# Attention normalised through VectorE block transpositions, a float32 output projection, and new orders, in a fused cross-attention and mixture-of-experts kernel

## What was changed

The attention is turned over, divided and turned back by VectorE transpositions in blocks of 32x32 (two of 128x512 out of PSUM, two of 128x256), instead of TensorE transpositions with ScalarE copies. The transposed data are not split: the output projection is four float32 matmuls instead of twelve of float32r, with the rows of Wo reordered on the host to fit. The second normalisation goes from VectorE to ScalarE, with the bias from GpSimd; its statistics move one turn later. The one-hot of the experts is made in two operations. In the part by expert, the first expert's rows come in four loads, VectorE normalises half an expert at a time between the outputs, and each scatter waits for its own 128 rows. The orders of the engines' parts in a turn, and the PSUM banks of the small tasks, are new.

```diff
-        av = sb("av", [P, 2, 2, S])
-
-        rec = sb("rec", [P, 2, TC, HH])
-        an = sb("an", [P, TC, D])
-        anT = sb("anT", [P, 2, KC, S], F32R)
+        tr = sb("tr", [P, 2, 2 * S])
+
+        rec = sb("rec", [P, 2, 2, S // 32])
+        an = sb("an", [P, 2, S])
+        anT = sb("anT", [P, 2, S])
+        w_o = sb("w_o", [P, KC, D])
...
-        BANK = {"V": 0, "C1T": 2, "MTb": 1, "R": 0, "C2T": 1, "X2T": 2, "XT": 2,
-                "NT": 1, "K": 0, "L": 2, "MTa": 1, "O": 0, "Q": 1}
+        BANK = {"MTb": 1, "V": 0, "R": 2, "XT": 1, "K": 0, "L": 2, "MTa": 1,
+                "O": 0, "X2T": 1, "Q": 2}
...
+            for t in range(GT):
+                sp.dma_start(g_rows[:, 0, t], slots_v[0, :, t]).then_inc(first_landed[t], 16)
...
+                        wait(pool, x2n_ready, b)
+                        apart(pool)
+                        g.tensor_scalar(rs2[:, 0], mv2[:, :, 1], EPS, None, ALU.add).then_inc(rs2_chain, 1)
+                        g.tensor_scalar(rs2[:, 1], mv2[:, :, 0], -1.0, None, ALU.mult).then_inc(rs2_chain, 1)
+                        pool.wait_ge(rs2_chain, 5 * b + 2)
+                        apart(pool)
+                        g.tensor_tensor(rows[:, s, :, RSTD], rs2[:, 0], expo[:, :], ALU.pow).then_inc(rs2_chain, 1)
+                        pool.wait_ge(rs2_chain, 5 * b + 3)
+                        apart(pool)
+                        g.tensor_tensor(rs2[:, 2], rs2[:, 1], rows[:, s, :, RSTD], ALU.mult).then_inc(rs2_chain, 1)
                         g.tensor_copy(rows[:, s, :, MEAN], mv2[:, :, 0]).then_inc(rs2_chain, 1)
...
-                    if t % 2 == 0:
-                        pool.wait_ge(y_chain, 4 * e + 2 * (t // 2 + 1))
+                    pool.wait_ge(y_chain, 6 * e + 3 * (t // 2) + t % 2 + 2)
...
+                def normalise2(st):
+                    if has(st, i, known):
+                        s = slot_of(slot, st)
+                        act.wait_ge(rs2_chain, 5 * (i + st + 1))
+                        wait(act, made["X2T"], i + st)
+                        for t in range(TC):
+                            r = a.activation(x2n[:, t], rows[:, s, t, 0:D], ACT.Identity,
+                                             scale=rows[:, s, t, RSTD:RSTD + 1], bias=rs2[:, 2, t:t + 1])
+                        r.then_inc(x2n_ready, 1)
...
-                def anT_high(st):
-                    if has(st, i, known):
-                        act.wait_ge(made["NT"], i + st + 1)
-                        wait(act, made["O"], i + st)
-                        flat("NT", anT[:, 0], high["NT"])
...
-                def sums_evac(half, st):
-                    if has(st, i, known):
-                        act.wait_ge(pv_done, QUADS * (i + st) + QUADS // 2 * (half + 1))
-                        wait(act, made["C2T" if half else "C1T"], i + st)
-                        a.activation(av[:, half], CB[:, :].rearrange("p (g t) -> p g t", g=2), ACT.Copy).then_inc(av_ready[half], 1)
...
-                high_part("Q", 2)
                 probabilities(0)
                 probabilities(1)
+                projected("Q", 2)
+                probabilities(2)
+                probabilities(3)
+                negmax_evac(1, 0)
+                normalise1(3)
                 values(0)
-                sums_evac(1, -1)
-                probabilities(2)
-                negmax_evac(1, 0)
-                probabilities(3)
-                normalise1(3)
+                high_part("Q", 2)
                 probabilities(4)
-                x2T_evac(-2)
                 probabilities(5)
+                mid_part("K", 2)
+                xnT_evac(3)
+                probabilities(6)
+                probabilities(7)
                 mid_part("Q", 2)
-                probabilities(6)
-                xnT_evac(3)
-                probabilities(7)
-                anT_high(-1)
-                expert_exp(-3)
                 xnT_high(3)
                 probabilities(8)
                 probabilities(9)
                 projected("K", 3)
+                normalise2(-2)
+                expert_exp(-3)
                 probabilities(10)
+                negmax_evac(0, 1)
                 probabilities(11)
-                negmax_evac(0, 1)
-                sums_evac(0, 0)
+                high_part("K", 3)
                 probabilities(12)
-                high_part("K", 3)
                 probabilities(13)
-                projected("Q", 3)
                 probabilities(14)
                 probabilities(15)
-                mid_part("K", 3)
...
+                def sums_T(half, st):
+
+                    if has(st, i, known):
+                        dve.wait_ge(pv_done, QUADS * (i + st) + QUADS // 2 * (half + 1))
+                        v.transpose(tr[:, half], CB[:, :]).then_inc(tr_ready[half], 1)
+
                 def softmax_rows(half, st):
                     if has(st, i, known):
-                        task, b = ("C2T" if half else "C1T"), i + st
-                        src = bank_of(task)[:, :].rearrange("p (q h e) -> p q h e", q=TC, e=32)
-                        dve.wait_ge(made[task], b + 1)
+                        b = i + st
+                        src = tr[:, half].rearrange("p (g n e) -> p g n e", g=2, e=32)
+                        dve.wait_ge(tr_ready[half], b + 1)
                         v.reciprocal(rec[:, half], src[:, :, :, DEP]).then_inc(rec_done[half], 1)
                         dve.wait_ge(rec_done[half], b + 1)
-                        wait(dve, made["NT"], b)
-                        v.tensor_tensor(an[:, :, half * P:(half + 1) * P].rearrange("p q (h d) -> p q h d", d=DEP),
+                        v.tensor_tensor(an[:, half].rearrange("p (n g d) -> p g n d", g=2, d=DEP),
                                         src[:, :, :, 0:DEP],
-                                        rec[:, half].rearrange("p q (h o) -> p q h o", o=1).to_broadcast([P, TC, HH, DEP]),
-                                        ALU.mult).then_inc(took[task], 1)
-
-                def anT_low(st):
-
-                    if has(st, i, known):
-                        dve.wait_ge(high["NT"], i + st + 1)
-                        v.tensor_tensor(anT[:, 1], bank_of("NT")[:, :].rearrange("p (c t) -> p c t", c=KC),
-                                        anT[:, 0].bitcast(F32), ALU.subtract).then_inc(took["NT"], 1)
+                                        rec[:, half].rearrange("p g (n o) -> p g n o", o=1).to_broadcast([P, 2, S // 32, DEP]),
+                                        ALU.mult).then_inc(an_ready[half], 1)
+
+                def attention_T(half, st):
+
+                    if has(st, i, known):
+                        dve.wait_ge(an_ready[half], i + st + 1)
+                        wait(dve, made["O"], i + st)
+                        v.transpose(anT[:, half], an[:, half]).then_inc(anT_ready[half], 1)
...
-                        v.tensor_tensor(oh[:, :, :], iota8[:, :, :],
-                                        expf[:, :].rearrange("p (q o) -> p q o", o=1).to_broadcast([P, TC, E]), ALU.is_equal
-                                        ).then_inc(route, 1)
+                        for t in range(TC):
+                            r = v.tensor_scalar(oh[:, t], iota8[:, t], expf[:, t:t + 1], None, ALU.is_equal)
+                        r.then_inc(route, 1)
...
                 statistics1(3)
                 maximum(0)
-                normalise2(-2)
+                attention_T(0, -1)
+                statistics2(-2)
                 maximum(1)
                 maximum(2)
-                softmax_rows(0, -1)
+                sums_T(1, -1)
                 maximum(3)
+                softmax_rows(1, -1)
                 maximum(4)
-                softmax_rows(1, -1)
                 maximum(5)
                 top_expert(-3)
                 maximum(6)
                 maximum(7)
+                attention_T(1, -1)
                 one_hot(-3)
-                anT_low(-1)
                 maximum(8)
                 maximum(9)
-                location(-3)
+                sums_T(0, 0)
                 maximum(10)
                 maximum(11)
+                location(-3)
                 residual_sum(-1)
                 maximum(12)
                 maximum(13)
-                statistics2(-1)
+                softmax_rows(0, 0)
                 maximum(14)
                 maximum(15)
...
-            def slots_normed(e):
-                dve.wait_ge(g_landed[e], 16)
+            def slots_normed(e, r):
+                if e and r == 0:
+                    dve.wait_ge(g_landed[e], 16)
                 if e >= 2:
-                    dve.wait_ge(gT_made, 2 * (e - 1))
-                for t in range(GT):
+                    dve.wait_ge(gT_made, 2 * (e - 2) + r + 1)
+                for t in (2 * r, 2 * r + 1):
+                    if e == 0:
+                        dve.wait_ge(first_landed[t], 16)
```

(143 more changed lines are left out.)

11 lines of the change are left out of this document (1 added, 10 removed).

## The program it belongs to

```python
def attention(x, ctx, mask, Wq, bq, Wk, bk, Wv, bv, Wo, bo):      # per batch and head
    q, k, v = x @ Wq + bq, ctx @ Wk + bk, ctx @ Wv + bv
    attn = softmax(q @ k.T / sqrt(16) + mask * -1e9)
    return (attn @ v) @ Wo + bo

def experts(x, wg, W, b):                                          # T = 4096 tokens, E = 8, C = T // E
    probs = softmax(x @ wg)
    idx = argmax(probs)
    mask = one_hot(idx, E)
    locations = cumsum(mask, axis=0) - mask                        # place among the tokens of that expert
    mask = mask * (locations < C)
    gate = sum(probs * mask)
    # token t goes to slot (idx, loc); each expert: rows @ W[e].T + b[e]; back, times gate
    return out

x = x + attention(layernorm(x), ctx, mask, ...)
x = x + experts(layernorm(x), wg, W, b)
```

## Baseline

| | |
|---|---|
| device time, median of 3 runs | 459.09 us (459.03 to 460.13) |
| the profiled execution | 460.94 us, span 459.2 us |
| TensorE matmul busy | 389.9 us, 85% |
| VectorE busy | 337.3 us, 73% |
| ScalarE busy | 294.8 us, 64% |
| GpSimd busy | 293.5 us, 64% |
| mean granted TensorE clock | 0.926 |

### One profiled run, no edit

The page is one execution under the profiler, slowest core; times in us unless marked ns, Lnnn a source line. Parts: engine busy times, 40 slices in busy tenths (PEclk is TensorE's granted clock), DMA queues, the critical chain, the costliest instruction groups (busy, mean ns, idle before and its releaser), DMA issues.

```text
span 459.2 us, 12448 instructions
## 1 busy us (share of the span) xinstructions
PE 389.9 (85%) x3588; PEld 307.5 (67%) x3588; DVE 337.3 (73%) x905; ACT 294.8 (64%) x597; POOL 293.5 (64%) x520
## 2 busy tenths in 40 slices
PE   0555879999999999999999999999999994179940
PEld 0452647778788787877788887878777763168830
DVE  6005646777789998989898998989898756269860
ACT  2524368988889797988879787878766761022200
POOL 3665654856767777777877777777743433417773
PEclk9955879999999999999999999999999998579995
DMA  6399564544446364644545373444552311185221
GB/s 204 94 279 300 194 180 108 168 115 129 142 124 166 107 179 119 173 140 117 154 131 167 100 201 87 138 132 124 154 152 83 96 48 45 36 271 166 101 102 58
DMA packets 59788, 64.12 MB, mean 140 GB/s; under 512 B 6531, under 2 KB 56677, under 8 KB 59618
## 3 DMA queue, kind: packets, MB, share of 16 engines
q1 hardware_dynamic: 54690, 51.01, 39.7%
q0 software_dynamic: 4224, 12.08, 7.4%
q10 hardware_dynamic: 832, 0.53, 0.4%
HBM read 21.59 MB, written 16.93 MB: 84 GB/s over the span
## 4 chain that ended last, share of the span: by engine, by line
PE 69%; DVE 12%; DMA 6%; issue 5%; POOL 3%; SPq 2%; ACT 1%; POOLq 0%; DVEq 0%; ACTq 0%
PE bank L1005 18%; PE bank L1052 13%; PE bank L1036 13%; PE bank L1022 13%; PE bank L996 7%; DVE mx L789 3%; PE bank L1130 2%; DVE g_y L966 2%; DMA ks<-parts 2%; DMA qs<-parts 2%; DVE ks L972 2%; POOL out L586 1%; DMA out<-ks,g_tok 1%; DVE ks L951 1%; SPq L349 1%
## 5 line engine op out<-in xcount | busy, mean ns | idle before, releaser
L789 DVE TENSOR_REDUCE mx<-bank 128x2 f32<-128x512 f32 x256 | 167.4, 686 | 37.9 <-PE bank L1036 34.8
L609 ACT ACTIVATE probs<-bank 128x512 f32<-128x512 f32 x256 | 144.5, 592 | 43.7 <-PE bank L1022 43.6
L1036 PE MATMUL bank<-ks,qs 99*128 99x256 bf16 x512 | 101.5, 281 | 6.0 <-DMA qs<-parts 3.4
L1022 PE MATMUL bank<-qs,ks 102*128 102x256 bf16 x512 | 99.2, 277 | 0.3 <-DMA qs<-nm_rows 0.2
L1052 PE MATMUL bank<-probs,v_sb 128*32 128x256 f32 x1024 | 69.5, 389 | 0.4 <-ACT probs L609 0.4
L1036 PEld LDWEIGHTS bank<-ks,qs 99*128 99x128 bf16 x512 | 46.5, 101 | 27.7 <-DVE mx L789 17.5
L1022 PEld LDWEIGHTS bank<-qs,ks 102*128 102x128 bf16 x512 | 41.7, 98 | 27.3 <-ACT probs L609 13.9
L482 POOL TENSOR_TENSOR qk<-qk,parts 128x512 f32<-128x512 f32 x32 | 37.3, 1166 | 14.4 <-ACT parts L664 14.3
L586 POOL DMA_INDIRECT out<-ks,g_tok x32 | 32.0, 1000 | 22.6 <-DVE ks L972 14.1
L552 POOL DMA_INDIRECT slots_d<-rows,sloti x32 | 33.2, 1038 | 18.4 <-issue 12.8
L1052 PEld LDWEIGHTS bank<-probs,v_sb 128*32 128x32 f32 x1024 | 26.8, 109 | 22.3 <-issue 8.2
(11 more groups left out here) (111 smaller groups left out, 746.0 us busy)
## 6 DMA issues: line engine op xcount, KB each, us to landing
ks<-parts SPq DMA_DIRECT2D x96, 128.0 KB, 2.5
qs<-parts SPq DMA_DIRECT2D x96, 128.0 KB, 2.5
slots_d<-weT POOLq DMA_DIRECT2D x8, 520.0 KB, 7.3
g_rows<-slots_d SPq DMA_DIRECT2D x8, 520.0 KB, 5.3
x_sb<-in_x SPq DMA_DIRECT2D x16, 256.0 KB, 3.4
c_sb<-in_ctx SPq DMA_DIRECT2D x16, 256.0 KB, 3.5
xr<-in_x SPq DMA_DIRECT2D x16, 256.0 KB, 3.1
out<-rows SPq DMA_DIRECT2D x16, 256.0 KB, 2.7
```

The source lines that it names most:

```text
L609: a.activation(probs[:, n % PROBS], P2[n % 2][:, :], ACT.Exp, scale=SCALE).then_inc(exp_done, 1)
L789: v.tensor_reduce(mx[:, h // HH, :, h % HH], P1[h % 2][:, :].rearrange("p (q t) -> p q t", q=TC), AX.X, ALU.max, negate=True).then_inc(max ...
L1022: r = t_.matmul(P2[n % 2][:, j * S:(j + 1) * S], ks[0:KROWS, slot, h, c * P:(c + 1) * P], qs[0:KROWS, slot, h, :], start=True, stop=True)
L1036: r = t_.matmul(P1[h % 2][:, q * S:(q + 1) * S], qs[0:XROW, s, h, q * P:(q + 1) * P], ks[0:XROW, s, h, :], start=True, stop=True)
```

## Expected

TensorE was taken to set the middle turn, with VectorE almost full; 459.1 us less 9 us for some 14 turns and 2 us at the end gave 448.0 us, range 441.5 to 455.5 us.

## Measured

The kernel now needs 3.8% less time.

The kernel takes 441.38 us (median; 439.93 to 445.71) where it took 459.61 us (459.03 to 460.17): 0.962 of the time before, 95% interval 0.955 to 0.969. The profiled execution is 441.2 us with a span of 439.3 us, at a mean granted TensorE clock of 0.931. The forecast was 448.0 us, from 441.5 to 455.5 us, so the median lies 0.1 us under its lower end. Every ratio here compares the executions in the faster of the chip's two states; one of all these executions, of 452.11 us, was in the slower one.

The account below looks back on a forecast made before the run.

Parts of the forecast that it names:

- this mechanism: Middle turns: TensorE, busy for all 20.74 us, sets the pace; what leaves its list shortens each turn until VectorE limits.
- its terms (1.32 and 0.33 us): TensorE's list per turn: three sets of four transpositions leave, 1.32 us; the output projection goes from 1.41 to 1.74 us.
- The step on VectorE: Middle turns: VectorE comes to about 19.5 us of 19.75 us; waits between it and TensorE make the turn about 20.1 us.
- these 0.35 us: Middle turn: expected waits between TensorE and VectorE, lengthening it from 19.75 us to about 20.1 us.
- Fourteen turns: Middle: some 14 turns' worth of the shortened work, giving 9 us in all.
- 0.65 us a turn: Middle: the expected gain of each turn, to about 20.1 us with waits between TensorE and VectorE.
- The end: After the last turn: first expert's rows in quarters, outputs no longer behind second expert's normalisations; about 2 us less.
- strongest way to the slower side: VectorE limits: block transpositions at twice the estimate, with stalls, make a 21.3 us turn, 466 us; chance of slower 0.08.

## Looking back

### Why the prediction was right in its direction, and where it failed

**The main cause.** A turn in the middle fell from 20.79 to 19.61 us, in the main because TensorE, busy in all of it before and after (186.9 of 187.1 us, then 176.5 of 176.5), lost twelve transpositions (3 x 0.44 us) and took 0.32 us more for the output projection (1.73 us for four float32 matmuls, 1.41 us for twelve float32r). That is 10.6 us over the nine turns from turn 3 to turn 12. With twelve transpositions put back on TensorE, nothing else touched, the turn was 20.89 us and the kernel took 456.2 us, against 441.4 us. The prediction had this mechanism, its terms (1.32 and 0.33 us) and its direction. The terms make 1.00 us of the 1.18 us; the rest has no term in it. It lies in the main in the scores, 7.74 us of a turn before and 7.48 us after, though 0.11 us of that only moved to the locations' record, which now follows another neighbour. In the turn of the kernel before one pair of score matmuls took 0.38 us where a pair next to it takes 0.22, and in the turn after none did. So a record can hold a short wait and still count as busy. What ended this one, the new orders or another part of the change, is not shown.

**But the shorter list was only worth this in the new orders.** With the new attention in the orders and banks of the kernel before, the kernel took 475.9 us, 3.8% more than the kernel before: TensorE stood idle for 4.4 and 5.2 us in two stretches of 60. The two engines are joined by two banks of scores. TensorE can fill them while VectorE does something else for a while, then it must wait; where VectorE has little else to do, it waits for TensorE. In those orders VectorE did a transposition and a stalled division between two maxima, 2.19 us, and TensorE then waited 1.22 us; a little earlier VectorE had waited 0.76 us for TensorE. A gap of 2.69 us in the same turn cost TensorE only 0.45 us; it had the output projection to do meanwhile. With VectorE's steps alone spread out, in the old orders of all else, the kernel took 452.8 us and the turn 20.26 us instead of 22.09 us. Part of that may be stalls and not places: the division's mean fell from 1.08 to 0.59 us and one small step went from 1.05 to 0.16 us. In the kernel after, with two steps set into one gap of 1.24 us, the turn stayed at 19.69 us; a gap of 2.2 us was never made there. What the remaining 0.65 us of the old orders hang on stays open. The prediction had no term for the orders and priced sums alone. The other extreme, that the orders by themselves shortened the turn, does not hold: before, TensorE's idle time there was 0.22 us in nine turns.

**The step on VectorE failed.** It said that VectorE comes to 19.5 us of a 19.75 us turn, and that waits make the turn 20.1 us; it gave no working for these 0.35 us. The transpositions cost what was estimated (0.71 and 0.43 us against 0.68 and 0.42 us). But VectorE came to only 18.7 us of a turn of 19.6, as before. The sum had taken all other steps as unchanged, and they moved both ways. Two small steps stopped stalling: the one that marks the late tokens, those past their expert's 512 slots, went from 1.00 to 0.17 us, and the one that subtracts the row maxima of the router from 0.75 to 0.16 us. Against that each of the two divisions rose from a mean of 0.42 us to 0.91 us, and a small copy from 0.15 to 0.45 us. The records also overlap (a transposition of 0.71 us lets the next step begin after 0.63 us), so busy time grows less than the sum of durations. And the turn had no such waits: TensorE was busy in all of it. With two more transpositions on VectorE, 0.7 us a turn, the turn stayed at 19.59 us and the kernel took 444.6 us, not told from the kernel after. So VectorE busy for 95% of a turn cost no waits in the new orders, and 89% of a turn went with 5.2 us of idle TensorE in 60 in the old ones: the sum does not decide it. Whether waits come at the 99% that the prediction had in mind, no run tested, since VectorE never came to it.

**Fourteen turns were too many, and 0.65 us a turn too little.** The two misses in part cancel: the forecast for the middle was 9 us; from the scores by key of the first turn to turn 12 it gave 12.3 us, about ten turns' worth at 1.18 us. From the locations of turn 12 to the first expert's load both kernels need 83.0 us. In the chain of the kernel after, these last turns hang for the most part on VectorE's maxima, divisions and small steps from 310 to 343 us; TensorE has no projections left to make for batches ahead. There the change gives nothing on the whole.

**The start was missed.** The second head's scores by key in the first turn began 6.6 us earlier (60.78 and 54.22 us), a third of the whole gain, and the prediction had no term for it. In the kernel before with only two waits of the start moved (TensorE's for the split weights, and ScalarE's split ahead of a part of K), the kernel took 455.6 us, 4.1 us less (1.7 to 5.1 us). That part is shown. Of the other 2.5 us, 1.4 us is, in these two executions, the transfer of the query parts ahead of these scores, 7.48 us before and 6.10 us after, which differed this much and more between other kernels; the rest was not taken apart.

**The end was half of what was forecast**: 1.05 us, not 2. The first quarter of the first expert's rows landed in 2.08 us instead of 3.79 us for all of them, and the first scatter began 10.5 us after the load was issued instead of 11.9 us; so 1.4 us was left at that point and 1.05 us at the end. No run had this part of the change by itself.

So the mechanism of the middle was rightly explained. The profiled executions differ by 19.9 us of span where the forecast had 11: 6.6 us more came from the start and 3.3 us more from the middle, and the end gave 1.0 us less. That the time came to the lower end of the range, and 0.1 us below it, is thus owed to terms that the forecast did not have. Its strongest way to the slower side was a VectorE above the old turn by transpositions at twice the estimate; that alone would be 19.5 + 2.2 = 21.7 us, not the 21.3 us that it gave. It did not happen: the transpositions cost what was estimated, and even in the old orders, with 475.9 us, VectorE was busy for only 54 of 60 us. What made that kernel slow was that the two engines waited for each other in turn.

### What to carry to other kernels

Where two engines hand buffers to each other, compare the gaps in the lists and not only the sums: how long does one engine do other things between two hand-overs, and how many buffers bridge that (here always two)? Shorten the list of the engine that is always busy, and in the same step even out the list of the one that takes on the work; the same operations took 441 us in one order and 476 us in another. Ask also what the other engine has to do while it waits. Look at the start by itself: a wait for split weights that were needed only later, and their splitting placed behind a part that waited for a transfer, cost about 4 us together.

### What the runs showed of the hardware

The division on VectorE (two inputs in SBUF, where one was in PSUM before) has two durations in the same kernel, 0.42 and 1.33 us. The slow one overlaps a GpSimd subtraction, and ends 0.3 us after it. VectorE in the timeline of the kernel after:

```profile
225.28 0.42 DVE L818 TENSOR_TENSOR an<-tr,rec 128x256 f32<-128x256 f32 x1
...
232.63 1.33 DVE L818 TENSOR_TENSOR an<-tr,rec 128x256 f32<-128x256 f32 x1
```

And GpSimd at the same times, preparing an indirect transfer (1.10 us) at the first and subtracting at the second:

```profile
224.67 1.10 POOL L563 DMA_INDIRECT slots_d<-rows,sloti  x1 [0.17 <-issue]
```

```profile
232.40 1.27 POOL L473 TENSOR_TENSOR cT<-c_sb,cT 128x512 fp32r<-128x512 f32 x1 [0.18 <-POOL cT L470]
```

The Trainium skill, on the page "SBUF — State Buffer", section "Who interferes with whom", says that a VectorE tensor_tensor with both inputs in SBUF contends with GpSimd's reads, and that the order of issue decides which of the two blocks. These rows agree: the division was issued 0.23 us after the subtraction and outlasted it. In the kernel before, the division with one input in PSUM ran beside the same subtraction and was not held:

```profile
226.40 0.42 DVE L808 TENSOR_TENSOR an<-bank,rec 128x256 f32<-128x256 f32 x1
```

```profile
226.37 1.28 POOL L467 TENSOR_TENSOR cT<-c_sb,cT 128x512 fp32r<-128x512 f32 x1 [0.18 <-POOL cT L464]
```

It follows that moving one engine's order can move another's stalls, though no run moved GpSimd's order alone: the mean of the division was 0.91 us here and 0.42 us in the kernel before, while the stall of the late-token step went.

One transfer at the start took very different times. The transfer of the query parts that stands in the chain ahead of the scores of the first turn, 128 KB a piece, took 7.48 us in the kernel before, 6.10 us in the kernel after, 3.89 us with the transpositions put back on TensorE and 8.17 us with those added to VectorE, each in one profiled execution. Executions of one and the same kernel before spread from 456.46 to 461.72 us; how much of that is such transfers isn't shown. Differences of 2 or 3 us between single executions of these kernels should not be explained.
